# Two weighted folds of a graph kernel in four 64x64 array tiles and two shared banks, with other row orders for the last graphs' transfers

### Which function is being tuned?

```python
# x: (16, 512, 64), adj: (16, 512, 512)
x = _layernorm(x + (adj / clip(sum(adj, 2), 1)) @ x)                  # MEAN
x = _layernorm(x + (adj @ x) @ W1.T)                                  # LINEAR
x = _layernorm(x + chebyshev_of_order_4(x, adj, W2) + b2)             # CHEB0, CHEB1, CHEB2
x = _layernorm(x + adj @ (x @ W3) + b3)                               # CONV
```

### Which lines change?

Three sections have two folds that are both weighted: LINEAR 1 and 2, LINEAR 5 and 6, CONV 5 and 6. In these the two folds take two banks together, one bank for each graph of the pairs instead of one for each step. Each fold is issued as matmuls with 64 rows (one graph's features), 64 columns of weights and 64 columns of output, where it was 128 rows, 64 columns and 128 columns of output; there are 16 for each fold instead of 8. All start after both products have been copied. VectorE adds each residual in two halves, one from each bank, after both folds.

The graphs 12 to 15 are loaded with another order of rows: eight transfers each with runs of 64 elements instead of four with runs of 128. Their x and output then go in the plain order. For the graphs that stay in blocks, x and output go in four transfers of 32 partitions for each graph instead of two of 128. The store of pair 6 moves from SyncE's queue to ScalarE's.

```diff
     return [step for fold_group in fold_groups for step in fold_group]
+SHARED = [tuple(folds_of(groups)) for _, groups in SECTIONS
+          if len(folds_of(groups)) == 2 and all(step[0] in (LINEAR, CONV) for step in folds_of(groups))]
 FOLDED = FIRST + [step for _, fold_groups in SECTIONS for step in folds_of(fold_groups)] + [LAST]
 NORM_STEPS = [step for step in FOLDED if step[0] in NORMS]
 PART_STEPS = [step for step in FOLDED if step[0] in (MEAN, CHEB2)]
...
 EARLY = 28
 FIRST_LATER = 32
+IN_HALVES = 48
 JOBS_IN = [0, 1, 3, 5, 8, 7, 0, 2, 3, 3] + [0] * 10
 JOBS = [list(range(FIRST_LATER + sum(JOBS_IN[:k]), FIRST_LATER + sum(JOBS_IN[:k + 1]))) for k in range(len(SECTIONS))]
 CENTRE_IN = {4: 4, 5: 5, 6: 6, 7: 7}
...
     group = 32
     groups = P // group
     a_blocks = adj.rearrange("b (k r v) (j m) -> b j r v k m", r=group, v=2, m=P)
-    x_blocks = x.rearrange("(q g) (i u r v) f -> q g u i r (v f)", g=2, u=2, r=group, v=2)
-    out_blocks = out.rearrange("(q g) (i u r v) f -> q g u i r (v f)", g=2, u=2, r=group, v=2)
+    a_halves = adj.rearrange("b (k r v) (w j m) -> b j w r v k m", r=group, v=2, w=2, m=2 * group)
+    x_blocks = x.rearrange("(q g) (i u r v) f -> q g i r u (v f)", g=2, u=2, r=group, v=2)
+    out_blocks = out.rearrange("(q g) (i u r v) f -> q g i r u (v f)", g=2, u=2, r=group, v=2)
     ctx = ExitStack()
     with ctx:
...
         def load_count(b):
-            return sum(16 * (1 if n * tiles < EARLY else groups) for n in range(b % A_BUFS, b + 1, A_BUFS))
+            return sum(16 * (1 if n * tiles < EARLY else groups if n * tiles < IN_HALVES else 2 * groups)
+                       for n in range(b % A_BUFS, b + 1, A_BUFS))
         def fill_count(use):
             return USES.index(use) + 1
...
                 return first_two[q % SLOTS][g][0:feat, :] if use[0] == "x" else first_two[q % SLOTS][g][feat:P, :]
             own = last_two[q % LAST_SLOTS][g]
             return own[0:feat, :] if use[0] == CHEB1 else own[feat:P, :]
+        def shared_of(step):
+            return next((both for both in SHARED if step in both), None)
         def wait_taken(engine, use):
...
             elif s in (CHEB0, CHEB1):
                 engine.wait_ge(power_done, power_count(s, n))
             else:
-                engine.wait_ge(y_done, norm_count(s, n))
+                both = shared_of((s, n))
+                engine.wait_ge(y_done, norm_count(*(both[1] if both else (s, n))))
         def others(t):
...
         def in_blocks(q, g):
-            return (2 * q + g) * tiles >= EARLY
+            return EARLY <= (2 * q + g) * tiles < IN_HALVES
         def parts_of(q):
-            return sum(2 if in_blocks(q, g) else 1 for g in range(2))
-        def tiles_of(t, g, u):
-            first = g * tiles + 2 * u
-            return t[:, first:first + 2, :].rearrange("p v f -> p (v f)")
+            return sum(groups if in_blocks(q, g) else 1 for g in range(2))
+        def part_of(t, g, i):
+            own = t[i * group:(i + 1) * group, g * tiles:(g + 1) * tiles, :]
+            return own.rearrange("r (u v) f -> r u (v f)", v=2)
         def graph_of(t, g):
             return t[:, g * tiles:(g + 1) * tiles, :].rearrange("p (u v) f -> p u (v f)", v=2)
...
             first = c // 2 * 2 * P + c % 2
             return slice(first, first + 2 * P - 1, 2)
+        def store_half(queue, g, h):
+            q = LAST[1]
+            queue.wait_ge(norm_done, norm_count(*LAST) + h)
+            queue.dma_start(out_view[q, g, :, h], graph_of(xf[q % SLOTS], g)[:, h, :])\
+                .then_inc(stored[q % SLOTS], 16)
         block = ctx.enter_context(nc.Block())
...
                     return
                 for j in range(groups):
                     own = to[j * group:(j + 1) * group, :, :].rearrange("r t m -> r (t m)")
-                    sp.dma_start(own.rearrange("r (v k m) -> r v k m", v=2, m=P), a_blocks[b, j])\
-                        .then_inc(a_loaded[b % A_BUFS], 16)
+                    if b * tiles < IN_HALVES:
+                        sp.dma_start(own.rearrange("r (v k m) -> r v k m", v=2, m=P), a_blocks[b, j])\
+                            .then_inc(a_loaded[b % A_BUFS], 16)
+                        continue
+                    own = own.rearrange("r (v k w m) -> r v k w m", v=2, w=2, m=2 * group)
+                    for w in range(2):
+                        sp.dma_start(own[:, :, :, w, :], a_halves[b, j, w]).then_inc(a_loaded[b % A_BUFS], 16)
             def load_half(b, u):
                 sp.dma_start(a_rows[b][:, 2 * u:2 * u + 2, :].rearrange("p v m -> p (v m)"), a_view[b, :, u])\
...
                     sp.wait_ge(bank_filled, fill_count(("x", q - SLOTS)))
                 for g in range(2):
                     if in_blocks(q, g):
-                        for u in range(2):
-                            sp.dma_start(tiles_of(to, g, u), x_blocks[q, g, u]).then_inc(x_loaded[q % SLOTS], 16)
+                        for i in range(groups):
+                            sp.dma_start(part_of(to, g, i), x_blocks[q, g, i]).then_inc(x_loaded[q % SLOTS], 16)
                     else:
                         sp.dma_start(graph_of(to, g), x_view[q, g]).then_inc(x_loaded[q % SLOTS], 16)
...
                 sp.wait_ge(norm_done, norm_count(CONV, q))
                 for g in range(2):
                     if in_blocks(q, g):
-                        for u in range(2):
-                            sp.dma_start(out_blocks[q, g, u], tiles_of(own, g, u)).then_inc(stored[q % SLOTS], 16)
+                        for i in range(groups):
+                            sp.dma_start(out_blocks[q, g, i], part_of(own, g, i)).then_inc(stored[q % SLOTS], 16)
                     else:
                         sp.dma_start(out_view[q, g], graph_of(own, g)).then_inc(stored[q % SLOTS], 16)
...
             load_x(7)
             load_a(14)
             load_a(15)
-            for q in range(pairs - 1):
+            for q in range(pairs - 2):
                 store(q)
             for h in range(2):
-                sp.wait_ge(norm_done, norm_count(*LAST) + h)
-                sp.dma_start(out_blocks[LAST[1], 0, h], tiles_of(xf[LAST[1] % SLOTS], 0, h))\
-                    .then_inc(stored[LAST[1] % SLOTS], 16)
+                store_half(sp, 0, h)
             for k in range(SLOTS):
-                sp.wait_ge(stored[k], 16 * (parts_of(k) + parts_of(k + SLOTS)))
+                sp.wait_ge(stored[k], 16 * (parts_of(k) + parts_of(k + SLOTS) + (2 if k == LAST[1] % SLOTS else 0)))
         @block.tensor
         def _(pe):
...
                                             skip_group_check=True)
                 return last
+            def weigh_shared(both):
+                for step in both:
+                    pe.wait_ge(pt_copied, copy_count(*step))
+                    wait_taken(pe, step)
+                for n, step in enumerate(both):
+                    matrix = fold_1 if step[0] == LINEAR else fold_3
+                    for t in range(tiles):
+                        for h in range(2):
+                            for g in range(2):
+                                mine = slice(g * feat, (g + 1) * feat)
+                                at_tile = (n * tiles + t) * feat
+                                first = t * P + h * feat
+                                last = nc.tensor.matmul(
+                                    bank_of(both[g])[h * feat:(h + 1) * feat, at_tile:at_tile + feat],
+                                    rows_t_of(*step)[mine, first:first + feat], matrix[mine, mine],
+                                    start=(n == 0 and t == 0), stop=(n == 1 and t == tiles - 1),
+                                    skip_group_check=True)
+                    last.then_inc(bank_filled, 1)
             def turn_x(q):
                 use = ("x", q)
                 pe.wait_ge(over_d_done, linear_count(q))
...
                         mix(q)
                 narrow = all(step[0] in (LINEAR, CONV) for step in folds)
+                if tuple(folds) in SHARED:
+                    weigh_shared(folds)
+                    continue
                 for step in folds:
                     fold(*step, narrow)
             for h in range(2):
...
                 last_copy(*LAST, h)
             for h in range(2):
                 last_square(*LAST, h)
+            q = LAST[1] - 1
+            act.wait_ge(norm_done, norm_count(CONV, q))
+            for g in range(2):
+                act.dma_start(out_view[q, g], graph_of(xf[q % SLOTS], g)).then_inc(stored[q % SLOTS], 16)
             for h in range(2):
-                act.wait_ge(norm_done, norm_count(*LAST) + h)
-                act.dma_start(out_blocks[LAST[1], 1, h], tiles_of(xf[LAST[1] % SLOTS], 1, h))\
-                    .then_inc(stored[LAST[1] % SLOTS], 16)
+                store_half(act, 1, h)
         @block.vector
         def _(dve):
...
                 dve.wait_ge(a_loaded[b % A_BUFS], load_count(b))
                 if q >= AT_SLOTS:
```

(27 more changed lines are left out.)

### What does the profiler show before the change?

The page is one execution under the profiler, slowest core; times in us unless marked ns, Lnnn a source line. Parts: engine busy times, 40 slices in busy tenths (PEclk is TensorE's granted clock), DMA queues, the critical chain, the costliest instruction groups (busy, mean ns, idle before and its releaser), DMA issues.

```text
span 250.5 us, 3606 instructions
## 1 busy us (share of the span) xinstructions
PE 236.8 (95%) x1331; PEld 110.0 (44%) x1331; DVE 146.0 (58%) x263; ACT 101.2 (40%) x176; POOL 107.3 (43%) x98
## 2 busy tenths in 40 slices
PE   7999999999999999999999999999999999999910
PEld 7774554444434334334434434543535343343700
DVE  0476975888761836969788768774303041646550
ACT  2543525320863635533222232212949237332310
POOL 1425284599720002253734845998200004175550
PEclk9999999999999999999999999999999999999985
DMA  6999899600083897930101101000000000000122
GB/s 228 404 341 356 197 211 213 108 3 0 1 165 86 184 187 147 177 65 0 42 4 42 42 0 46 0 0 0 3 0 4 0 0 0 3 0 1 44 59 68
DMA packets 29778, 21.48 MB, mean 86 GB/s; under 512 B 1216, under 2 KB 27904, under 8 KB 29760
## 3 DMA queue, kind: packets, MB, share of 16 engines
q1 hardware_dynamic: 29240, 20.84, 34.3%
q0 software_dynamic: 256, 0.26, 0.5%
q10 hardware_dynamic: 264, 0.13, 0.2%
HBM read 19.14 MB, written 2.10 MB: 85 GB/s over the span
## 4 chain that ended last, share of the span: by engine, by line
PE 89%; DMA 5%; ACT 1%; POOL 1%; DVE 0%; POOLq 0%; issue 0%
PE pt L529 63%; PE ring L536 5%; DMA a_rows<-in_adj_dram 5%; PE ring L550 3%; PE ring L592 3%; PE ring L588 3%; PE ring L484 3%; PE ring L545 2%; PE ring L496 2%; PE ring L560 2%; PE pt L474 1%; PE pt L626 1%; POOL rstd L1066 1%; ACT pt_sb L696 0%; POOLq L121 0%
## 5 line engine op out<-in xcount | busy, mean ns | idle before, releaser
L1012 POOL TENSOR_TENSOR rstd<-var_eps,minus_half 128x8 f32<-128x8 f32 x31 | 50.5, 1641 | 116.7 <-DVE var_eps L850 116.7
L529 PE MATMUL pt<-at,z 128*64 128x512 f32 x384 | 84.9, 595 | 0.0
L529 PE MATMUL pt<-at,xf 128*64 128x512 f32 x240 | 53.9, 595 | 0.0
L529 PEld LDWEIGHTS pt<-at,z 128*64 128x64 f32 x384 | 26.9, 137 | 49.9 <-issue 49.7
L674 ACT ACTIVATE pt_sb<-pt 128x512 f32<-128x512 f32 x39 | 23.2, 596 | 62.2 <-PE pt L529 61.7
L858 DVE TENSOR_TENSOR xf<-y,rstd 128x512 f32<-128x512 f32 x31 | 25.9, 837 | 26.9 <-POOL rstd L1012 26.9
L700 ACT ACTIVATE square<-y 128x512 f32<-128x512 f32 x31 | 19.6, 633 | 45.0 <-DVE y L845 33.9
L529 PEld LDWEIGHTS pt<-at,xf 128*64 128x64 f32 x240 | 16.8, 137 | 30.5 <-issue 30.3
L868 DVE TENSOR_TENSOR z<-ring,inv_sum 128x512 f32<-128x512 f32 x16 | 10.4, 683 | 32.6 <-PE ring L536 32.6
L529 PE MATMUL pt<-at,centred 128*64 128x512 f32 x128 | 29.0, 595 | 0.0
L801 DVE STREAM_TRANSPOSE at<-a_rows 128x512 f32<-128x512 f32 x36 | 23.0, 687 | 4.6 <-DMA a_rows<-in_adj_dram 4.6
(11 more groups left out here) (83 smaller groups left out, 222.5 us busy)
## 6 DMA issues: line engine op xcount, KB each, us to landing
a_rows<-in_adj_dram SPq DMA_DIRECT2D x36, 256.0 KB, 6.0
a_rows<-in_adj_dram SPq DMA_DIRECT2D x5, 1024.0 KB, 8.7
a_rows<-in_adj_dram SPq DMA_DIRECT2D x4, 512.0 KB, 5.0
centred<-in_x_dram SPq DMA_DIRECT2D x18, 64.0 KB
out_dram<-xf SPq DMA_DIRECT2D x16, 64.0 KB
centred<-in_x_dram SPq DMA_DIRECT2D x7, 128.0 KB
out_dram<-xf SPq DMA_DIRECT2D x7, 128.0 KB
z<-in_L_gnn_weight_dram POOLq DMA_DIRECT2D x2, 64.0 KB, 5.9
```

The costliest lines, as they stand in the source:

```text
L529: last = nc.tensor.matmul(pt[n % 2][g * feat:(g + 1) * feat, :], source[:, g * tiles + c, :], at[q % AT_SLOTS][:, g, c, :], start=(c == 0) ...
L1012: nc.gpsimd.tensor_tensor(cols_of(rstd, q), cols_of(var_eps, q), minus_half[:, :], ALU.pow)\
```

### How long did it take before?

| | |
|---|---|
| median of 3 executions | 252.68 us (251.77 to 255.75) |
| profiled execution, its time | 252.46 us |
| its span in the trace | 250.5 us |
| TensorE busy | 236.8 us (95%) |
| VectorE, ScalarE, GpSimd busy | 146.0, 101.2, 107.3 us |
| share of TensorE in the chain that ended last | 89% |
| products (L529) in that chain | 62.8% |
| narrow folds (L545) in that chain | 2.5% |

### What did the forecast say?

It took TensorE to bound the kernel where the change acts, busy for 236.8 of 250.5 us. Sum: 252.7 + 0 (folds) + 1.5 (loads) - 0.7 (end) = 253.5 us, range 250.6 to 257.5.

### What happened to the run time?

Run time went down by 1.3%.

| | before | after |
|---|---|---|
| median | 252.50 us (251.77 to 255.75, 6 executions) | 249.26 us (248.44 to 249.49, 6 executions) |
| profiled execution: time, span | 252.46, 250.5 us | 248.44, 246.6 us |
| TensorE busy | 236.8 us | 234.5 us |
| share of TensorE in the chain | 89% | 90% |
| weighted folds in the chain | L545, 2.5% | L590 (shared), 1.4%, and L567 |

The ratio is 0.9867 with a 95% interval of 0.9843 to 0.9891: the changed kernel is 1.3% faster, 3.2 us. I had forecast 253.5 us.

A forecast was written before the change was run, and what follows sets the result against it.

The forecast's parts named there:

- The end: After the last norms: the last two stores go out about 1 us earlier, shared folds delay norms up to 0.5 us; 0.7 us gained.
- The loads: Graph 12 lands 4 to 6 us later, at 95 to 97 us, delaying VectorE's power and the product reading it; 1.5 us lost.
- The shared folds: In each of three sections, shorter matmuls against waiting for the second copy: 0.2 us lost to 0.2 us won, counted as 0.
- Its own upper end for the matmuls: A section's 64 fold passes stay at 1.3 to 1.8 us if each keeps half its weight load or issue limits it.
- the middle of its estimate: A section's fold matmuls, 1.79 us before: about 0.9 us if four tiles run side by side, otherwise 1.3 to 1.8 us.
- The way to the other side: Tiles fully side by side (0.9 us less per section, 0.7 us given back), load within slack, end gains 1 us: 251.0 us.

### Why was the prediction wrong: it had no term for the draining of the last stores?

The cause of the gain is that the stores of the last pairs drain faster. With their addresses ordered with a dimension of 4 outermost, as in the kernel before, they went out at a DMA share of about 0.28 and 70 to 86 GB/s, and the kernel ended 7.64 us after its last norm. In the plain order, 128 rows outermost, they reached a share of 0.99 and 263 GB/s, and it ended 2.33 us after it. With only this order put back in the changed kernel the time went from 249.26 to 253.46 us and the gain was gone. This shape alone brought back 4.4 us behind the last norm. The prediction had 253.5 us; the kernel took 249.26 us, 1.3% less than before. Against its sum of three terms:

- **The end.** It expected 0.7 us of gain: the last stores issued about 1 us sooner, since pair 6's had left SyncE's queue, less a part of the up to 0.5 us by which shared folds would delay the last norms. This is the step that failed. It looked at when a store is issued, and had no term for the time in which the issued stores drain. In the trace before, the last issue was over at 244.93 us and the span ended at 250.5 us, with a DMA share of 0.27 to 0.29 without a break until about 249.4 us. The landing was worth 7.64 - 2.33 = 5.3 us. With pair 6's store back on SyncE's queue the kernel took 249.11 us, so the queue, which was the reason given, was worth nothing in the medians and 0.7 us in the trace.
- **The loads.** It expected graph 12 to land 4 to 6 us later and 1.5 us lost, as its runs were halved to 256 bytes. The graph was turned 1.84 us earlier, at 89.31 us, and nothing was lost. The short runs did cost something, so the direction held and the size did not: from the first issue of the load to its first block turned it is 7.74 us with runs of 512 bytes put back and 8.19 to 8.67 us in the four traces whose load has the short runs, 0.5 to 0.9 us instead of 4 to 6. The term was scaled by the number of runs, and twice as many runs took 6 to 12% longer. What the prediction left out was larger: in the kernel before the same stretch took 91.15 - 81.28 = 9.87 us with the same long runs. What differs there from the kernel that took 7.74 us are the x transfers in front of the load in the same queue, of which all had a dimension of 4 outermost before. Between 76 and 80 us they ran no faster in the changed kernel (77 and 65 GB/s against 86); the traces part behind them, at 80 to 82 us, with 154 against 95 GB/s. That fits a backlog of slow x transfers that held the load up before. No run put the x transfers alone back, so that they are the cause is argued and not shown.
- **The shared folds.** They cost 1.8 us: from the first weighted fold's turn to the end of the last norm it is 195.22 us with them, and 193.42 us both in the kernel before and in the changed kernel without them. The prediction expected the wait on the second copy to cancel the shorter matmuls: nearly nothing, within 0.2 us a section. The mechanism was right and the balance was not. Its own upper end for the matmuls, 1.8 us, would already have lost 0.7 us a section, so the 0.2 us was too narrow for its own estimate. The matmuls fell from 1.79 to 1.16 us, more than the middle of its estimate; TensorE then stood 0.86 us for the copy instead of 0.7 us, and the product that followed showed 7.02 instead of 6.87 us. In the second of the three sections that is 0.61 + 0.25 + 1.16 + 7.02 = 9.04 us against 1.79 + 6.87 = 8.66 us, 0.38 us lost; in the first it is 0.33 us. In the last, from the fold's turn to the end of the last norm, it is 244.27 - 233.16 = 11.11 us against 242.86 - 232.77 = 10.09 us, 1.0 us lost, since the norms of the folded pairs come later there and stand in front of the last residual in VectorE's order. For this the prediction had up to 0.5 us. Without the shared folds the changed kernel took 246.91 us.

By spans the sum closes: 250.5 us, less 5.3 us of draining, plus 1.8 us of shared folds, less 0.4 us because the first weighted fold started earlier in the run that was profiled (49.05 against 49.44 us), is 246.6 us. So the transfers gain 5.3 us, and the new folds give a third of it back. Of the 5.3 us the order of the last two pairs' stores is shown to hold 4.4 us; the rest lies with pair 6's queue, worth 0.7 us in a trace, and with differences that no run separates.

The way to the other side that the prediction named, 251.0 us, had full overlap of the tiles, a load within VectorE's slack and a gain of 1 us at the end as its reasons. The load did stay within the slack, but the matmuls of a section fell by 0.63 us and not by 0.9 us, and the kernel was faster for another reason.

The Trainium skill, "DMA: Bandwidth & Descriptors", section "Why a DMA increments its semaphore by 16 and not by 1", says that a transfer is spread over the largest number of engines, up to 16, that divides the slowest dimension of both sides. For a dimension of 4 that is 4 of 16, and the measured shares of about 0.28 against 0.99 agree.

The Trainium skill, "TensorEngine Tiling (Array Packing)", section "Key Properties", says that tiles can load weights and multiply in parallel, and that changing the mode of tiling drains TensorE. The 64 passes in 1.16 us agree with the first. The products fit the second, at a price of about 0.15 us: those of 32 passes take, behind a fold in their own tiling, 128x64, 6.87 to 6.93 us in every trace, and behind matmuls in 128x128 or 64x64 tiles 7.02 to 7.04 us. The gap of 0.25 us between the copy and the first 64x64 matmul, against 0.04 us before a matmul that keeps its mode (one in 128x128 at 150.32 us), may belong to it too, but TensorE had been idle for the 0.61 us of the copy by then, and no run isolates it.

### What carries over to other kernels?

At the end of a kernel, read the DMA share and the rate between the last norm and the end of the span, not only when the last store is issued: here a level share near a quarter, going on after the last issue, came from the shape of the transfers and not from their queue. (Small transfers whose issuing set the rate had the same share, but only while they were being issued.) Put a large dimension outermost on both sides of a store, even if the layout has to be changed earlier for it. Before merging two small steps to make their matmuls cheaper, count what the first one was covering: here 0.63 us less of matmul cost 0.86 us of waiting.

### What was not expected of the hardware?

- 64 matmul passes with 64 rows, 64 columns of weights and 64 columns of output took 1.16 us, 18 ns a pass, with the clock at its full level (granted 1.00). The 32 passes of twice the rows and twice the columns took 1.79 us, 56 ns a pass. A quarter of the work took a third of the time, although each pass has its own weight load.
- Halving the runs of a load from 512 to 256 bytes lowered its rate only by about 15%: 167 and 208 GB/s in two stretches of 4 us, against 228 and 215 GB/s.
- Transfers of 32 partitions and 32 KB did not use the engines well either. The changed kernel issues eight of them for pair 5 and the DMA share stays at 0.28 and 68 GB/s from 241 to 242 us. Eight such issues took 3.60 us in the run with pair 6 on SyncE's queue, 0.45 us each, which is 73 GB/s: here the issuing seems to set the rate, as each landed 1.6 us (median) after its issue.
